# Causal attention with two steps of TensorE at a time, squares on VectorE, and the first row maxima one tile earlier

## The diff under test

In causal attention TensorE takes two steps per turn: the scores of s and s+1, then the products of s-2 and s-1, then the extras of both steps. The exponentials get a fourth buffer. In the windowed attention the squares for the layernorm sums move from GpSimd to VectorE, one step behind their casts. The five units of the first head (four maxima and their row) are done at tiles 27 to 31 of the projection, where four were done at tiles 28 to 31 and the row behind the last tile; the last v projections take three tiles where they took four, and the PSUM banks of the units are numbered to match.

```diff
@@ -133,7 +133,8 @@
     e.wk = lambda dc: ar[:, o_w + dc * 1024: o_w + (dc + 1) * 1024]
     e.wv = lambda dc: ar[:, o_w + 8192 + dc * 1024: o_w + 8192 + (dc + 1) * 1024]
     e.wq, e.wo = e.wk, e.wv
-    e.ptA = lambda s: ar[:, o_p + s % 3 * 1024: o_p + s % 3 * 1024 + 1024]
+    pt_at = (o_p, o_p + 1024, o_p + 2048, 6144)
+    e.ptA = lambda s: ar[:, pt_at[s % 4]: pt_at[s % 4] + 1024]
 
 
     o_x, o_qT, o_kT, o_fv, o_wfv, o_wqk, o_z, o_y = 7168, 15360, 23552, 31744, 39936, 44032, 52224, 60416
@@ -401,11 +403,14 @@
     pe.wait_ge(*g.on("cstb"))
     for dc in range(DC):
         pe_q(pe, e, 0, 0, dc)
-    for s, (tc, hp, tj) in enumerate(STEPS):
+    for s in range(0, len(STEPS), 2):
+        tc, hp, tj = STEPS[s]
         pe_scores(pe, e, s)
+        pe_scores(pe, e, s + 1)
         if s > 1:
             pe_pv(pe, e, s - 2)
-        for i in extras_at(tc, hp, tj):
+            pe_pv(pe, e, s - 1)
+        for i in list(extras_at(tc, hp, tj)) + list(extras_at(tc, hp, tj + 1)):
             pe_extra(pe, e, tc, hp, i)
     pe_pv(pe, e, len(STEPS) - 2)
     pe_pv(pe, e, len(STEPS) - 1)
@@ -681,7 +686,7 @@
     if c == 0:
         return range(32 * max(0, t - 2) // 6, 32 * max(0, t - 1) // 6)
     if c == 3:
-        return range(8 * t, 8 * t + 8) if t < 4 else range(0)
+        return range(32 * min(3, t) // 3, 32 * min(3, t + 1) // 3)
     return range(4 * t, 4 * t + 4)
 
 
@@ -780,6 +785,8 @@
         for i in v_part(l, k // 8, k % 8):
             if i % 8 == 7:
                 act_p_v(act, e, l, k // 8 * 4 + i // 8)
+        for u in early_units(k):
+            act_unit(act, e, l, u)
     act_p_rn(act, e, l, 31)
 
 
@@ -900,12 +907,12 @@
 
 def unit_bank(j):
 
-    return 6 if j < 4 or j % 2 else 2
+    return 6 if j < 5 or j % 2 == 0 else 2
 
 
 def unit_before(j):
 
-    return j - 2 if j > 4 else j - 1 if 0 < j < 4 else None
+    return j - 2 if j > 5 else j - 1 if 0 < j < 5 else None
 
 
 def score_bank(s):
@@ -1203,11 +1210,10 @@
 
 def early_units(k):
 
-    return max_units(0)[k - 28:k - 27] if k > 27 else []
+    return max_units(0)[k - 27:k - 26] if k > 26 else []
 
 
 def pe_attention(pe, e, l):
-    pe_unit(pe, e, l, ("row", 0, 0, 0))
     for s in range(len(FSTEPS)):
         pe_win_scores(pe, e, l, s)
         for u in UNITS[s][0]:
@@ -1234,6 +1240,9 @@
             dve_unit(dve, e, l, u)
         for u in UNITS[s][1]:
             dve_unit(dve, e, l, u)
+        c, dcs = casts_at(*FSTEPS[s - 1]) if s > 0 else (0, ())
+        for dc in dcs:
+            fa_square(dve, e, l, c, dc)
         if k > 0 and rows_at(n, k - 1) is not None:
             dve_fa_nmr(dve, e, l, rows_at(n, k - 1))
         c, dcs = apply_at(n, k)
@@ -1256,7 +1265,6 @@
 def act_attention(act, e, l):
 
     g = e.g
-    act_unit(act, e, l, ("row", 0, 0, 0))
     for s, (n, k) in enumerate(FSTEPS):
         c0 = min(p[3] for p in parts(n, k))
         act.wait_ge(*g.on("fs_mm", l, s))
@@ -1326,7 +1334,6 @@
         c, dcs = casts_at(n, k)
         for dc in dcs:
             fa_cast(pool, e, l, c, dc)
-            fa_square(pool, e, l, c, dc)
         c, dcs = apply_at(n, k)
         for dc in dcs:
             pool_fa_t2(pool, e, l, c, dc)
```

## The computation

```python
# causal attention, 16 heads of 64
q = x @ Wq.T; k, v = split(x @ Wkv.T); q = q * 64 ** -0.5
sim = where(causal_mask, -max, q @ k.T)
e = exp(sim - max(sim));  out = (e @ v) / (sum(e) + 1e-8);  x = layernorm(x + out @ Wo.T)
# then two layers, each:
h = shift_token(x);  q, k, v = split(h @ wqkv, 3)         # 8 heads of 64
q = l2norm(q) * qs;  k = l2norm(k) * ks;  q, k = rotary_xpos(q, k)
x = x + local_attention(q, k, v) @ wo                     # windows of 512, own and previous one, softmax
h = shift_token(x);  h = (h - mean(h)) / sqrt(var(h) + 1e-5) * lg + lb
a, g = split(h @ w1 + b1);  x = x + (a * gelu(g)) @ w2 + b2
# and a last layernorm over x plus its value ahead of the two layers
```

## Where the time went without the edit

| | |
|---|---|
| measured time, median of 3 | 2234.8 us |
| the profiled execution: its own time, its span | 2233.12 us, 2231.6 us |
| cores, span | 2220.3 to 2231.6 us |
| busy share TensorE, VectorE, ScalarE, GpSimd | 90%, 41%, 42%, 30% |
| the chain that ended last, by engine | TensorE 76%, ScalarE 7%, issue 6%, VectorE 5%, GpSimd 4%, DMA 1% |
| from about 134 to 580 us | the causal attention, 320 steps |
| from about 593 to 704 us, 1389 to 1495 us | the projection of the two layers |
| from about 707 to 930 us, 1500 to 1725 us | their windowed attention |

### Profiler output for the unedited kernel

One profiled execution on the slowest core, in us unless ns is written; L12 is line 12 of the kernel. 1 busy time (PEld: TensorE's weight loads), 2 busy tenths in 40 slices (PEclk: granted clock), 3 DMA queues, 4 the chain that ended last, 5 costly groups with the idle time before them and its releaser, 6 DMA issues.

```text
span 2231.6 us, 31734 instructions; the slowest of 8 cores (2220.3 to 2231.6 us)
## 1 busy us (share of the span) xinstructions
PE 2015.5 (90%) x10896; PEld 819.0 (37%) x10896; DVE 919.9 (41%) x1290; ACT 928.7 (42%) x1333; POOL 669.2 (30%) x969
## 2 busy tenths in 40 slices
PE   6988889998897887899999999988878999999995
PEld 2432222332343333344444444433323444444442
DVE  1013343413687656322432211785564223434326
ACT  1345667877676545411121120765454111222200
POOL 1021110101264456422131100544574421324203
PEclk9998999999998999999999999999999999999997
DMA  9320010100621200276214520203001893048302
GB/s 209 63 39 1 1 39 1 39 1 2 132 76 25 34 1 2 38 116 113 38 29 76 76 43 7 69 7 53 1 1 20 136 162 63 1 81 156 75 6 75
DMA packets 64872, 117.48 MB, mean 53 GB/s; under 512 B 7356, under 2 KB 9532, under 8 KB 64720
## 3 DMA queue, kind: packets, MB, share of 16 engines
q0 software_dynamic: 46000, 81.80, 23.5%
q1 hardware_dynamic: 18720, 33.65, 4.9%
HBM read 171.70 MB, written 16.78 MB: 84 GB/s over the span
## 4 chain that ended last, share of the span: by engine, by line
PE 76%; ACT 7%; issue 6%; DVE 5%; POOL 4%; DMA 1%; DVEq 0%; SPq 0%; ACTq 0%; POOLq 0%
PE PS L1436 14%; PE PS L1364 13%; PE PS L1366 13%; PE PS L392 5%; PE PS L700 4%; PE PS L372 3%; PE PS L297 3%; PE PS L305 3%; PE PS L922 3%; PE PS L250 2%; PE PS L733 2%; ACT AR L1265 2%; ACT AR L562 2%; PE PS L244 2%; PE PS L1162 1%
## 5 line engine op out<-in xcount | busy, mean ns | idle before, releaser
L1364 PE MATMUL PS<-AR 128*128 128x512 bf16 x1344 | 513.0, 382 | 5.3 <-DVE AR L1491 5.3
L1366 PE MATMUL PS<-AR 128*128 128x512 bf16 x1344 | 512.8, 382 | 0.0
L1436 PE MATMUL PS<-AR 128*128 128x512 bf16 (+1 forms) x1408 | 318.8, 380 | 7.5 <-DVE AR L1491 7.5
L1491 DVE SCALAR_TENSOR_TENSOR AR<-PS,FBIA,AR 128x512 bf16<-128x512 f32 (+1 forms) x176 | 131.9, 750 | 466.3 <-ACT AR L1462 466.3
L562 ACT ACTIVATE AR<-PS 128x1024 bf16<-128x1024 f32 (+1 forms) x320 | 270.2, 905 | 128.1 <-PE PS L372 126.6
L1462 ACT ACTIVATE AR<-PS,FBIA 128x512 bf16<-128x512 f32 (+1 forms) x176 | 120.7, 687 | 472.0 <-PE PS L1366 462.6
L1615 POOL DMA_DIRECT2D AR<-fw1p x172 | 92.7, 546 | 434.6 <-PE PS L1366 389.6
L1265 ACT ACTIVATE AR<-PS 128x1024 bf16<-128x1024 f32 x144 | 144.1, 1001 | 166.0 <-PE PS L1170 164.9
L1436 PEld LDWEIGHTS PS<-AR 128*128 128x128 bf16 (+1 forms) x1408 | 134.0, 97 | 193.8 <-issue 44.8
L1364 PEld LDWEIGHTS PS<-AR 128*128 128x128 bf16 x1344 | 132.3, 98 | 168.1 <-issue 12.1
L1366 PEld LDWEIGHTS PS<-AR 128*128 128x128 bf16 x1344 | 132.3, 98 | 160.0 <-issue 3.9
(11 more groups left out here) (144 smaller groups left out, 2632.1 us busy)
## 6 DMA issues: line engine op xcount, KB each, us to landing
AR<-fw1p POOLq DMA_DIRECT2D x172, 256.0 KB, 5.3
AR<-fw POOLq DMA_DIRECT2D x42, 256.0 KB, 6.8
XT<-xt SPq DMA_DIRECT2D x32, 256.0 KB, 7.7
xin_spill<-XT SPq DMA_DIRECT2D x32, 256.0 KB, 3.8
AR<-rot SPq DMA_DIRECT2D x32, 256.0 KB, 5.0
XT<-xin_spill POOLq DMA_DIRECT2D x32, 256.0 KB, 8.3
out_xt<-XT SPq DMA_DIRECT2D x32, 256.0 KB, 2.3
AR<-wkvT POOLq DMA_DIRECT2D x16, 256.0 KB, 13.4
```

What stands on the lines that cost most here:

```text
L1364: pe.matmul(out=bank(e, ch, 0, 512, 0, hcs), lhsT=e.w1(c, 0)[:, dc * 128:dc * 128 + hcs], rhs=e.h2n(ch, dc), start=(dc == 0), stop=(dc == ...
L1366: i = pe.matmul(out=bank(e, 2 + ch, 0, 512, 0, hcs), lhsT=e.w1(c, 1)[:, dc * 128:dc * 128 + hcs], rhs=e.h2n(ch, dc), start=(dc == 0), stop ...
L1436: i = pe.matmul(out=bank(e, 4 + j % 2), lhsT=e.w2(c)[0:HCS[c], j % 8 * 128:j % 8 * 128 + 128], rhs=e.u(c)[0:HCS[c], j // 8 * 512:j // 8 * ...
L1491: dve.scalar_tensor_tensor(out=e.u(c)[0:hcs, ch * 512:(ch + 1) * 512], in0=bank(e, ch, 0, 512, 0, hcs), scalar=e.B1A(l, c)[0:hcs, 0:1], in ...
```

## Measured

Faster: a run takes 1.1% less time than it did.

The changed kernel takes 2209.2 to 2212.2 us where the kernel before took 2234.7 to 2237.9; the ratio is 0.9887, with a 95% interval of 0.9864 to 0.9909, so it is about 25 us faster (20 to 30). Its profiled execution took 2210.03 us, with a span of 2208.4.

What follows compares the result with a forecast made beforehand. The prediction took TensorE's order and waits to bound most of the chain. Causal attention 10, squares 16 and first row 4 sum to 30 us, so 2205 us, range 2187 to 2222.

Steps and rivals of the forecast that it cites:

- The squares: Windowed attention: moving sixteen squares a layer off GpSimd shortens TensorE's mask waits, 8 us a layer, 16 in all.
- Causal attention: Two steps per turn save array turns, but ScalarE holds pairs without extras at about 1.84 us; 10 us gained.
- its bound: Causal attention: two turns of four dropped, 0.16 us for a pair, over 160 pairs 26 us at most.
- The strongest way to a slower end: Blocks 2 and 3: scores in bursts cost 112 pairs 11 us net, VectorE delays maxima; 2246 us, chance of slower 0.03.
- The first row: Start of windowed attention: the longest wait, 2.5 us for the row's cast, shrinks; 2 us a layer, 4 in all.

## Review

### Why the prediction was right in the whole and wrong in its parts

The forecast was 30 us faster, from three terms; 25 us were measured. The direction held, and the largest term is the main cause. But all three terms were sized wrong, one for a reason that matters, and the sum came close in part by luck: the squares gave 4 us more than was counted, the other two 9 us less, and some of what causal attention did give came from the clock, which the forecast did not count.

**The squares: forecast 16 us, measured 20.** This is the main cause of the measured gain. GpSimd cast and squared the residual ahead of the masks in its queue, and TensorE's products waited 17.9 us for masks in the first layer; with the sixteen squares of a layer on VectorE (426 ns each, 1038 on GpSimd) they wait 5.1. With this part alone windows 2 and 3 of the two layers became 20.6 us shorter, and the other stages stayed within what the cores differ by. The Trainium skill, "GPSIMD Engine Reference", section "8. Key points", says that VectorE is about twice as fast in elementwise work; the trace agrees, at 2.4 times here. The term was mis-sized in one step: the forecast let 8 of the 17.9 us go, since casts and masks would still nearly fill a step of GpSimd, and 12.8 went. It also left out that the waits cost clock. Before, the longest mask wait was followed by a stretch at the lower level (columns: stretch, its length, busy time of TensorE, weight loads, VectorE, ScalarE, GpSimd, granted clock, DMA share, GB/s):

```profile
805.60 0.64 PE L1192 MATMUL PS<-AR 128*64 128x256 bf16 x4 [3.54 <-POOL AR L1297]
```

```profile
801.00:805.00 4.00, 1.06 (x10) 0.33 (x8) 2.36 (x2) 1.02 (x1) 3.71 (x8) 1.00 0.02 4
805.00:809.00 4.00, 3.40 (x24) 1.41 (x24) 1.23 (x1) 0.40 (x1) 3.70 (x8) 0.57 0.00 0
```

After a wait of 3.54 us the clock granted is 0.57 on average over 4 us, most of it at 1.2 of 2.4 GHz. The changed kernel spends no time at that level in window 2, where the kernel before spent 3.4 or 6.8 us there on every core. This is a small part of the gain: cores with 6.8 us took 0.9 to 1.5 us longer in the window than cores with 3.4.

**Causal attention: forecast 10 us, measured 4.4.** The idea, that turns between 64-row and 64-column matmuls cost time, is right, and even sized too low: a pair of steps takes TensorE 1.52 us in place of 1.75, so 0.23 us are saved and not 0.16. The Trainium skill, "TensorEngine Tiling (Array Packing)", section "Tiling Modes", says that changing the tiling mode drains TensorE; the trace agrees in that such a change costs time, with 0.32 us from scores to products where two products of one mode lie 0.21 to 0.24 apart. With exponentials cut to half the two-step order won 25.0 us; the forecast had 26 as its bound, by the smaller price.

The step that failed is what ScalarE takes back. The forecast said that a pair without extras would be held at 1.84 us in place of 1.75, and a pair with extras would keep its gain, so that half of block 2 would win. In fact block 2 lost 5.9 us, and it is the pairs with extras that lost. In a plain head of block 2 (heads 1 to 3) the pairs without extras mostly took 1.66 us, less than before, and the two pairs that came next, with eight extras each, took 4.57 and 4.00 us, where it had been 3.58 and 3.53: ScalarE had not caught up, and their second scores waited for it. Three things were missed:

- The loss is not 0.09 us a pair. With two steps per turn all four score banks are filled at once, and the second scores of a turn stand in TensorE's queue ahead of the products and extras. Whatever delays that one exponential stops TensorE with work behind it. Scores waited 39.2 us for exponentials where it had been 8.1 (in block 2 alone 14.3 and 1.6), and a plain head of block 2 grew from 15.21 to 15.98 us.
- ScalarE does more in these turns than two exponentials: a reciprocal of the sums (0.62 us) pushed the wait of one turn to 1.04 us, and in one head of block 2 a layernorm row cost 2.73 us. That head alone grew by 3.5 us, more than half of the loss of the block; before, a q projection ran in the same pause. Some of this is clock, which fell behind that wait: on the median core block 2 had 3.4 us at the lower level after and none before, and cores with 3.4 us in both kernels took 122.0 and 126.4 us, a loss of 4.4.
- In turns with extras ScalarE idles, and the time cannot be carried over to the next turn, as there is no free score bank. Spreading the same extras evenly over the turns won 3.6 us in block 2 and 3.9 in block 3, and the waits for exponentials fell to 27.8 us. (The same spread with one step per turn lost 4.5 and 3.4, since products then waited 17.7 us for the logarithm of the sums, 6.8 before.)

In the plain heads of block 1 three pairs of four have extras, and each of the four became 0.14 to 0.23 us shorter. The block's gain of 10.4 us is even larger than the turns saved there (32 pairs at 0.23 us are 7.4). The rest goes with the clock: the median core had 17.1 us of that block at the lower level before and 8.5 after, and cores with 10.2 us in both kernels took 100.2 us before and 92.4 to 94.2 after, 6 to 8 us less. This is read from the cores of two executions, and what brought the clock up was not tested. The waits of the products for masks and sums fell too, over all blocks from 12.6 to 1.6 us, which the forecast did not count; in block 1 they fell from 3.3 to 0.2, but there the scores' waits for exponentials rose from 0.8 to 3.8.

The strongest way to a slower end had named this mechanism, scores in bursts that lose more than they win in blocks 2 and 3, and priced it at 11 us, and added that VectorE would hold up the maxima. Blocks 2 and 3 lost 6.4 us, somewhat more than half of that; the maxima were held up little: in the first layer's windows two new waits of TensorE for them came to 1.5 us, where its waits for masks fell by 12.8.

**The first row: forecast 4 us, measured 0.5.** The row did come earlier: the first exponential of a layer came 2.3 and 1.5 us sooner. But the window behind it grew by 2.1 and 1.2 us. The forecast itself had said that VectorE's queue stays as long, and then did not follow it into the window: the maxima of the second head stand behind the last projection tiles there. TensorE before and after, and VectorE before and after:

```profile
707.27 0.58 PE L968 MATMUL PS<-CSTB,AR 128*128 128x128 bf16 x4 [2.50 <-DVE AR L1020]
...
710.87 0.50 PE L947 MATMUL PS<-AR 64*128 64x384 bf16 x2 [0.48 <-DVE AR L995]
```

```profile
706.63 0.39 PE L1169 MATMUL PS<-AR 64*128 64x512 bf16 x2 [1.20 <-DVE AR L828]
...
710.28 0.51 PE L954 MATMUL PS<-AR 64*128 64x384 bf16 x2 [1.96 <-DVE AR L1002]
```

```profile
709.70 0.69 DVE L801 SCALAR_TENSOR_TENSOR AR<-AR 128x512 bf16<-128x512 f32 x1 [1.30 <-POOL AR L840]
710.31 1.01 DVE L995 TENSOR_REDUCE AR<-PS 128x2 f32<-128x256 f32 x2
```

```profile
708.99 0.81 DVE L808 SCALAR_TENSOR_TENSOR AR<-AR 128x512 bf16<-128x512 f32 x1 [1.30 <-POOL AR L847]
709.72 1.01 DVE L1002 TENSOR_REDUCE AR<-PS 128x2 f32<-128x256 f32 x2
```

The wait of 2.50 us for the row's cast is gone, but TensorE now waits 1.20 us for the last projection tile, and 1.96 us where the same place had waited 0.48, as VectorE gets to those maxima only 0.6 us earlier: 3.16 us in place of 2.98. The early row moved a wait. This part was not run alone; but with the squares alone or the two-step order alone the projection and window 0 of the first layer took 115.9 to 116.0 and 31.5 to 31.7 us, as before, so the shift comes with this part.

The last stage was 2.3 us longer in the profiled execution. The change does not touch it, and in the other kernels run here it lay between 520 and 524 us, so nothing is read from it but this: behind the last exponential the median core had 31.0 us at the lower level of the clock before and 37.0 after.

### What to carry to other kernels

A queue that holds side work ahead of what the critical engine waits for is the first place to look: moving 16 squares a layer off GpSimd gave more than four times what the reordering of TensorE's 320 steps gave. Before grouping steps to save switches, check that the engine between the two halves (here ScalarE) still gets its work early and that a buffer stays free: with all score banks filled by one turn, an order that won 25.0 us beside exponentials of half the length won 4.4 beside whole ones. Grouped work wants the filler spread over the turns, so that few turns are shorter than the other engine needs, but with enough of it left ahead of the products that wait for another engine at the start of a head; the even spread won 7.5 us in two blocks and lost 1.8 in one such place. And a stage that starts earlier is worth only what the next engine's queue lets through.

### What the runs showed of the hardware

A switch between 64-row and 64-column matmuls costs about 0.1 us: scores to products is 0.32 us from start to start, a change of weights within one mode 0.21 to 0.24. Pairs of such matmuls, one for each half of the array, run side by side: four scores of 512 columns took 0.61 us, where four matmuls over the whole array took 1.04. The clock fell to its lower level in windowed attention behind a wait of 3.54 us, and in causal attention behind one of 2.73 us; there, over the 4 us from 382 us, it was granted at 0.61:

```profile
382.00:386.00 4.00, 2.65 (x11) 0.81 (x12) 0.69 (x1) 3.08 (x4) 0.00 (x0) 0.61 0.01 2
```

So each of these two waits was followed by matmuls at the lower clock, and cost more than itself.
